# Attention in units of six heads over two PSUM banks

## The diff under test

A unit becomes six heads of one graph over two slots, with the scores of three heads in one bank and of three in the next. TensorE makes the scores of heads in one 32-row group, then those of the next group. Score and turned banks become one pair each instead of two single ones. Bias, maxima, halves and turns work on a whole unit (768 columns); the exponentials keep their size and are spread over two slots. Lags, the slots of the turns of h, and DVE's order within a slot change too.

```diff
 LAYER0_PLAN = dict(
-    weigh=1, exp=1, turn=2, pt=2, pt_lo=3, values=4, close=[7, 11, 15, 19],
-    h=[7, 9, 11, 13], h_lo=[8, 10, 12, 14], stats=[0, 1, 2, 3], eps=4, apply=[5, 6, 7, 8], bias=9, late=1)
+    weigh=0, exp=[1, 2], turn=2, pt=3, pt_lo=3, values=5, close=[8, 12, 16, 20],
+    h=[7, 9, 11, 13], h_lo=[8, 10, 12, 14], stats=[0, 1, 2, 3], eps=4, apply=[5, 6, 7, 8], bias=9)
 LAYER3_PLAN = dict(
-    weigh=1, exp=1, turn=2, pt=2, pt_lo=3, values=4, close=[7, 11, 15, 19],
-    turn_out=[8, 12, 16, 20], out=[9, 13, 17, 21], oT_lo=[9, 13, 17, 21], y=[10, 14, 18, 22],
-    h=[7, 10, 11, 14], h_lo=[8, 11, 12, 15], stats=[0, 1, 2, 3], eps=4, apply=[5, 6, 7, 8], late=1)
+    weigh=0, exp=[1, 2], turn=2, pt=3, pt_lo=3, values=5, close=[8, 12, 16, 20],
+    turn_out=[9, 13, 17, 21], out=[10, 14, 18, 22], oT_lo=[10, 14, 18, 22], y=[11, 15, 19, 23],
+    h=[7, 8, 11, 12], h_lo=[8, 9, 12, 13], stats=[0, 1, 2, 3], eps=4, apply=[5, 6, 7, 8])
...
-    UNITS = SLOTS
-
-    ps_s = [ps(f"ps_s{i}") for i in range(2)]
-    ps_pt = [ps(f"ps_pt{i}") for i in range(2)]
+    UNITS = 2 * G
+    ROWS = HPC // 2
+
+    ps_s, ps_pt = ps("ps_s", ROWS), ps("ps_pt", ROWS)
...
+    def units_due(j, n, lag):
+
+        back, slot = 1, n - lag
+        while slot < 0:
+            back, slot = back + 1, slot + SLOTS
+        return [] if slot % 2 else [(j - back, back, slot // 2)]
...
-            if due(u - 1):
-                pe.wait_ge(scores_taken, u - 1)
-            for c in range(C):
-                last = nc.tensor.matmul(ps_s[n % 2][:, c * P:(c + 1) * P], qT[par][lo:lo + HD, c, g * P:(g + 1) * P],
-                                        kT[par][lo:lo + HD, c, g * P:(g + 1) * P], start=True, stop=True)
+            if due(u):
+                pe.wait_ge(scores_taken, u)
+            for i in range(ROWS):
+                for c in range(C):
+                    lo = HD * (ROWS * (m % 2) + i)
+                    last = nc.tensor.matmul(ps_s[:, i, c * P:(c + 1) * P], qT[par][lo:lo + HD, c, g * P:(g + 1) * P],
+                                            kT[par][lo:lo + HD, c, g * P:(g + 1) * P], start=True, stop=True)
             last.then_inc(scores_done, 1)
...
# TensorE, per slot
-                scores(j - 1, 1, 1 - par, n)
-                q, back, m = lagged(j, n, PLAN["values"])
-                if m % 4 or not PLAN["late"]:
-                    values(q, (par + back) % 2, m)
+                for q, back, m in units_due(j, n, 0):
+                    scores(q, (par + back) % 2, m)
+                of_values = units_due(j, n, PLAN["values"])
+                for q, back, m in of_values:
+                    if m % 2:
+                        values(q, (par + back) % 2, m)
                 for k in pieces(n):
                     project(j, par, k)
-                if m % 4 == 0 and PLAN["late"]:
-                    values(q, (par + back) % 2, m)
+                for q, back, m in of_values:
+                    if m % 2 == 0:
+                        values(q, (par + back) % 2, m)
                 for _, g in due_in(n, PLAN["h"]):
                     ph.turn_h(pe, j + 1, 1 - par, g)
...
# DVE, per slot
-                q, back, m = lagged(j, n, PLAN["weigh"])
-                bias_scores(q, back, (par + back) % 2, m)
                 if not masked:
                     for back, g in due_in(n, PLAN["oT_lo"]):
                         take_oT_lo(j - 1 - back, g)
                     for back, g in due_in(n, PLAN["y"]):
                         take_y(j - 1 - back, g)
+                for back, g in due_in(n, PLAN["close"]):
+                    close(j - 1 - back, (par + 1 + back) % 2, g)
+                for q, back, m in units_due(j, n, PLAN["weigh"]):
+                    bias_scores(q, (par + back) % 2, m)
                 for _, g in due_in(n, PLAN["h_lo"]):
                     ph.take_hT_lo(dve, j + 1, 1 - par, g)
-                for back, g in due_in(n, PLAN["close"]):
-                    close(j - 1 - back, (par + 1 + back) % 2, g)
-                q, _, m = lagged(j, n, PLAN["pt_lo"])
-                take_probs_lo(q, m)
+                for q, _, m in units_due(j, n, PLAN["pt_lo"]):
+                    take_probs_lo(q, m)
```

More of the change, by code:

```diff
@@ L239, in sb, with ps @@
         return self.ctx.enter_context(self.nc.sbuf_tensor(f"{self.name}_{name}", shape, dt))
-    def ps(self, name):
-        return self.ctx.enter_context(self.nc.psum_tensor(f"{self.name}_{name}", [P, 512], F32))
+    def ps(self, name, banks=1):
+        shape = [P, 512] if banks == 1 else [P, banks, 512]
+        return self.ctx.enter_context(self.nc.psum_tensor(f"{self.name}_{name}", shape, F32))
     def sem(self, name):
@@ L521, in attention_phase @@
     v_rest = [sb(f"v_rest{i}", [P, D], F32) for i in range(2)]
[L522 to L526, removed]
+    sc = [sb(f"sc{i}", [P, ROWS, C, P], F32) for i in range(2)]
+    pr = [sb(f"pr{i}", [P, ROWS, C, P], F32) for i in range(2)]
+    pt_hi, pt_lo = ([sb(f"pt_{part}{i}", [P, ROWS, C, P], F16) for i in range(2)] for part in ("hi", "lo"))
+    nm = [sb(f"nm{i}", [P, ROWS, C], F32) for i in range(2)]
     rc = sb("rc", [P, H], F32)
@@ L593, in attention_phase, with six @@
     block = ctx.enter_context(nc.Block())
-    def lagged(j, n, lag):
-        return (j - 1, 1, n - lag) if n >= lag else (j - 2, 2, n - lag + UNITS)
+    def units_due(j, n, lag):
[3 more added lines that the diff above has]
+        return [] if slot % 2 else [(j - back, back, slot // 2)]
+    def six(bank):
+        return bank[:, :, 0:D].rearrange("p i (c n) -> p i c n", c=C)
     @block.sync
@@ L628, in _, with scores @@
     def _(pe):
-        def scores(q, back, par, n):
+        def scores(q, par, m):
             if not real(q):
                 return
-            u, g, lo = UNITS * q + n, n // 4, HD * (n % 4)
-            if n == 0:
+            u, g = UNITS * q + m, m // 2
+            if m == 0:
                 pe.wait_ge(qk_taken, 2 * C * (q + 1))
-            if due(u - 1):
-                pe.wait_ge(scores_taken, u - 1)
-            for c in range(C):
-                last = nc.tensor.matmul(ps_s[n % 2][:, c * P:(c + 1) * P], qT[par][lo:lo + HD, c, g * P:(g + 1) * P],
-                                        kT[par][lo:lo + HD, c, g * P:(g + 1) * P], start=True, stop=True)
+            if due(u):
[5 more added lines that the diff above has]
+                                            kT[par][lo:lo + HD, c, g * P:(g + 1) * P], start=True, stop=True)
             last.then_inc(scores_done, 1)
@@ L668, in project, with turn_probs @@
                 last.then_inc(ph.proj_done, 1)
-        def turn_probs(q, n):
+        def turn_probs(q, m):
             if not real(q):
                 return
[L673 to L678, removed]
+            u = UNITS * q + m
+            pe.wait_ge(exp_done, ROWS * (u + 1))
+            if due(u):
+                pe.wait_ge(pt_lo_done, u)
+            for i in range(ROWS):
+                for c in range(C):
+                    last = nc.tensor.transpose(ps_pt[:, i, c * P:(c + 1) * P], pr[m % 2][:, i, c, :], ph.ident[:])
@@ L679, in turn_probs, with values @@
             last.then_inc(pt_turned, 1)
-        def values(q, par, n):
+        def values(q, par, m):
             if not real(q):
                 return
-            u, g, r = UNITS * q + n, n // 4, n % 4
+            u, g = UNITS * q + m, m // 2
             pe.wait_ge(pt_hi_done, u + 1)
             pe.wait_ge(pt_lo_done, u + 1)
-            if r == 0:
+            if m % 2 == 0:
                 pe.wait_ge(v_lo_done, G * q + g + 1)
-            if r == 0:
                 if due(G * q + g):
@@ L692, in values @@
                     pe.wait_ge(ob_ready, G * q + g)
[L693 to L701, removed]
+            for i in range(ROWS):
+                for c in range(C):
+                    h = HPC * c + ROWS * (m % 2) + i
+                    mm, out = nc.tensor.matmul, ps_o[:, VS * h:VS * h + HD + 1]
+                    hi, mid, lo = (v[par][:, g, VS * h:VS * h + HD + 1] for v in (v_hi, v_mid, v_lo))
+                    mm(out, pt_hi[m % 2][:, i, c, :], hi, start=True, stop=False)
+                    mm(out, pt_hi[m % 2][:, i, c, :], mid, start=False, stop=False)
+                    mm(out, pt_hi[m % 2][:, i, c, :], lo, start=False, stop=False)
+                    mm(out, pt_lo[m % 2][:, i, c, :], hi, start=False, stop=False)
+                    last = mm(out, pt_lo[m % 2][:, i, c, :], mid, start=False, stop=True)
@@ L746, in iteration @@
                         project_out(j - 1 - back, g)
-                q, _, m = lagged(j, n, PLAN["turn"])
-                turn_probs(q, m)
+                for q, _, m in units_due(j, n, PLAN["turn"]):
+                    turn_probs(q, m)
         pipeline(quads, iteration)
@@ L766, in take_qk, with exponentials @@
                                  scale=q_scale if t % 2 == 0 else 1.0).then_inc(qk_taken, 1)
-        def exponentials(q, n):
+        def exponentials(q, m, i):
```

(52 more changed lines are left out.)

## The program it belongs to

```python
# layer 0 (layer 3 is the same with its own bias, without the mask, and with an output projection)
q, k, v = split_heads(h @ Wq + bq), split_heads(h @ Wk + bk), split_heads(h @ Wv + bv)
scores = einsum('bhqd,bhkd->bhqk', q, k) / sqrt(HD) + beta * adj
scores = where(adj > 0, scores, -9e15)
out = einsum('bhqk,bhkd->bhqd', softmax(scores), v)
# layer 3: a = q.k * SCALE + adj; rows whose scores are all 0 give 0; out @ Wo.T + bo
# around each: h = relu(layernorm(x)); x = x + layer(h)
```

## Baseline

| what | value |
|---|---|
| time, median of 3 runs | 3235.02 us |
| the profiled execution: time, span | 3238.93 us, 3237.2 us |
| TensorE matmul busy, whole span | 3083.9 us (95%) |
| DVE, ACT, POOL busy | 76%, 53%, 29% |
| score matmuls (L640), idle of the engine just before | 491.3 us busy, 2.3 us idle |
| layer 0, 300 to 340 us: TensorE busy, granted clock | 40.00 of 40 us, 1.00 |
| layer 3, 2780 to 2830 us: TensorE, DVE, ACT busy | 50.00, 39.82, 29.41 of 50 us |
| DVE split of a turned h (L445), 128x384 | 555 ns |
| DVE L908 with 12 elements, L893 with 384 | 172 ns, 550 ns |

### Profiler output for the unedited kernel

One profiled execution on the slowest core, in us unless ns is written; L12 is line 12 of the kernel. 1 busy time (PEld: TensorE's weight loads), 2 busy tenths in 40 slices (PEclk: granted clock), 3 DMA queues, 4 the chain that ended last, 5 costly groups with the idle time before them and its releaser, 6 DMA issues. The chain is left out here.

```text
span 3237.2 us, 66321 instructions
## 1 busy us (share of the span) xinstructions
PE 3083.9 (95%) x24000; PEld 2666.9 (82%) x24000; DVE 2465.2 (76%) x6286; ACT 1701.4 (53%) x4221; POOL 942.0 (29%) x1021
## 2 busy tenths in 40 slices
PE   7999999999899998799997899999699999999998
PEld 6888888887788887699996798888488888888887
DVE  5777777777588887577777677777688788888876
ACT  5666666665354544244444244433365666656553
POOL 1211211110044444055555045444312222221210
PEclk9999999997899999899998899999799999999996
DMA  2101101101221121222222221112200101011000
GB/s 80 47 24 47 47 24 47 47 29 46 71 69 59 57 68 68 96 98 98 98 99 74 91 69 60 56 60 68 78 24 24 47 24 47 24 36 35 24 27 21
DMA packets 147202, 178.98 MB, mean 55 GB/s; under 512 B 5825, under 2 KB 146881, under 8 KB 146881
## 3 DMA queue, kind: packets, MB, share of 16 engines
q1 hardware_dynamic: 146880, 174.74, 16.5%
HBM read 111.81 MB, written 62.91 MB: 54 GB/s over the span
## 5 line engine op out<-in xcount | busy, mean ns | idle before, releaser
L776 ACT ACTIVATE l_pr<-l_sc,l_nm 128x128 f32<-128x128 f32 x1536 | 501.9, 394 | 55.6 <-DVE l_nm L872 53.5
L640 PE MATMUL l_ps_s<-l_kT,l_qT 32*128 32x128 f32 x3072 | 491.3, 293 | 2.3 <-DVE l_sc L869 2.3
L640 PEld LDWEIGHTS l_ps_s<-l_kT,l_qT 32*128 32x128 f32 x3072 | 391.5, 191 | 93.0 <-issue 79.2
L992 POOL TENSOR_TENSOR l_v_rest<-l_v,l_v_hi 128x384 f32<-128x384 f32 x128 | 113.8, 889 | 957.6 <-ACT l_v_hi L796 957.3
L469 PE MATMUL l_ps_proj<-w_hi,l_hT_hi 128*128 128x384 f32 x960 | 368.8, 384 | 6.6 <-DVE l_lin L1784 4.5
L787 ACT ACTIVATE l_pt_hi<-l_ps_pt 128x384 f16<-128x384 f32 x512 | 247.9, 484 | 234.9 <-PE l_ps_pt L678 234.2
L893 DVE SCALAR_TENSOR_TENSOR l_pt_lo<-l_ps_pt,l_pt_hi 128x384 f16<-128x384 f32 x512 | 281.8, 550 | 65.2 <-ACT l_pt_hi L787 61.5
L471 PE MATMUL l_ps_proj<-w_hi,l_hT_lo 128*128 128x384 f32 x960 | 323.7, 337 | 0.0
L470 PE MATMUL l_ps_proj<-w_lo,l_hT_hi 128*128 128x384 f32 x960 | 323.4, 337 | 0.0
L872 DVE TENSOR_REDUCE l_nm<-l_sc 128x3 f32<-128x384 f32 x512 | 283.2, 553 | 17.5
L460 PE MATMUL l_ps_proj<-l_hT_hi,w_hi 128*128 128x512 f32 x576 | 256.2, 445 | 8.1 <-DVE l_hT_lo L445 6.8
(11 more groups left out here) (289 smaller groups left out, 8903.6 us busy)
## 6 DMA issues: line engine op xcount, KB each, us to landing
l_x<-mid SPq DMA_DIRECT2D x32, 768.0 KB, 4.7
mid<-l_x SPq DMA_DIRECT2D x30, 768.0 KB, 3.8
l_x<-in_x_dram SPq DMA_DIRECT2D x16, 768.0 KB, 4.7
l_adj<-in_adj_dram SPq DMA_DIRECT2D x48, 256.0 KB, 5.0
l1a_x<-mid SPq DMA_DIRECT2D x16, 768.0 KB, 6.9
l1b_x<-mid SPq DMA_DIRECT2D x16, 768.0 KB, 5.6
h_mid<-l1a_cs SPq DMA_DIRECT2D x15, 768.0 KB, 4.8
mid<-l1b_x SPq DMA_DIRECT2D x15, 768.0 KB, 7.1
```

Source lines behind the costliest of these rows:

```text
L640: last = nc.tensor.matmul(ps_s[n % 2][:, c * P:(c + 1) * P], qT[par][lo:lo + HD, c, g * P:(g + 1) * P], kT[par][lo:lo + HD, c, g * P:(g + ...
L776: last = nc.scalar.activation(pr[n % 2][:, c, :], sc[n % 2][:, c, :], ACT.Exp, bias=nm[n % 2][:, c:c + 1])
```

## Forecast, written ahead of the run

The prediction took TensorE, with no free time in both attention stages, to bound the kernel: 3235 - 77 (scores) + 69 (waits for DVE's split) + 14 (clock) + 5 (longer tail) = 3246 us, range 3200 to 3290.

## Measured

Slower: a run takes 0.74% more time than it did.

The changed kernel took 3258.72 us (median of 4 runs, 3256.58 to 3261.5) beside 3234.97 us of the kernel before on the same chip: ratio 1.0074, 95% interval 1.0056 to 1.0091, so 24 us slower. The prediction was 3246 us, slower.

A forecast was written before the change was run, and what follows sets the result against it.

The forecast's parts named there:

- saving on the scores: Both attention stages: 512 groups of score matmuls joined in pairs to 256, saving about 0.30 us each, 77 us in all.
- waits of the turns of h: Layer 3, slots 8 and 12: TensorE waits for DVE's split, some 2.6 + 2.3 us per quad, 69 us in 14 quads.
- only TensorE's own stream and new waits on it count: Both attention stages: TensorE has no free time, its idle time before the score matmuls being 2.3 us in all.
- one change in and out of the 32-row matmuls fewer: Scores, each six-head unit: one entry to and exit from 32-row matmuls is saved, about 0.30 us.
- the step from one row group to the next: Scores, inside a six-head unit: going between row groups is assumed to cost nothing, a condition of the 77 us saving.
- other way: Scores: second row group's loads and matmuls overlap the first's, 0.1 us more per unit, clock holds; about 3205 us; faster 0.36.
- DVE and ACT have room: Both attention stages: these two engines have spare time, unlike TensorE; no size was given.
- The clock, put at 14 us: TensorE in layer 3: idle lowers the granted clock, allowed at 0.5 us for each of 28 stalls, 14 us.
- The sum: Whole kernel: 3235 less 77 saved, plus 69 waits, 14 clock and 5 longer tail, gives 3246 us; slower 0.52.

## Looking back

### Why the prediction was right in direction, and what it mis-sized

The prediction set a saving on the scores against new waits of the turns of h in layer 3, and called the kernel slower, 3246 us; it took 3258.7 us. The main cause of the outcome is that the larger units make TensorE's own work about 160 us shorter, and more than that was given back: TensorE idles 133 us more, chiefly in two new waits on in-order queues, 70.0 us on DVE's split of h and 67.6 us on ACT's exponentials, and loses some 50 us more to the lower clock that follows some of them. Moving DVE's split ahead of the scores' work in layer 3 took the changed kernel from 3258.7 to 3196.7 us; putting both halves of the exponentials in one slot in layer 0 took it to 3201.9 us; with both it took 3141.0 us, 0.9701 of the kernel before (0.9685 to 0.9717). So the two cures returned 118 of the some 184 us that were given back (160 + 24); of the rest some 8 us lie in layer 0 and the others in layer 3.

The 160 us are an estimate from the traces. Idle is a layer's time less TensorE's busy time. While TensorE works at 1.2 GHz its 512-column matmuls start 0.43 us apart instead of 0.23, so 0.46 of that busy time is put down to the clock (in the order of the table 49.8, 100.0, 42.1, 61.9, 119.5, 106.9 and 68.8 us were worked at that clock). What is left is TensorE's own work.

| layer, kernel | time | idle | clock | own work |
|---|---|---|---|---|
| 0, before | 856.4 us | 35.8 us | 23 us | 798 us |
| 0, changed | 845.4 us | 81.2 us | 46 us | 718 us |
| 0, halves of the exponentials together | 784.5 us | 49.1 us | 19 us | 716 us |
| 3, before | 968.2 us | 40.1 us | 28 us | 900 us |
| 3, changed | 1002.0 us | 128.2 us | 55 us | 819 us |
| 3, with both cures | 947.9 us | 75.8 us | 49 us | 823 us |
| 3, and ACT's half of h earlier | 930.5 us | 71.3 us | 32 us | 828 us |

- **That only TensorE's own stream and new waits on it count: right.** In the kernel before, TensorE stood still 0.07 us in 690 us of layer 3. Layers 1 and 2, which the diff leaves alone, took 1412.6 us before and 1412.4 us after.
- **The saving on the scores, put at 77 us: mis-sized, it was about 160 us.** The prediction counted one change in and out of the 32-row matmuls fewer per unit, 0.30 us, and took the step from one row group to the next as free. The 0.30 us held: with all six heads in one row group a unit took 1.53 us where two groups of three took 1.74, and the instruction just ahead of a group, which takes 0.20 us instead of 0.11, pays its 0.09 us once instead of twice. What was left out is that matmuls of two row groups overlap: with two row groups a unit took 1.19 us, 0.34 less. The prediction had such an overlap only in its other way, at 0.1 us. Together that is 0.64 us per unit, 164 us for 256 units, beside the 160 us of the table. With all six heads in one row group the kernel took 3344.8 us, 86 more.
  The Trainium skill, "TensorEngine Tiling (Array Packing)", Tiling Modes, Key Properties, says that a change of the tiling mode drains the engine, while different tiles load and multiply in parallel. The trace agrees with both: 0.30 us for the change, 0.34 us of overlap.
- **The waits of the turns of h in slots 8 and 12 of layer 3, put at 69 us in 28 stalls: right.** The trace has 70.0 us in 29. The chain was read from operations of half the width: add, maximum and absolute maximum were put at 0.98, 0.87 and 0.87 us and measured 0.99, 0.87 and 0.86. With the split ahead of them all but 2.1 us went.
- **"DVE and ACT have room": the step that failed.** ACT was busy 51% of the span, and yet TensorE waited 67.6 us for its exponentials, 48.8 of them in layer 0. Room on average says nothing of order: the second half of the exponentials stood behind copies of v, which themselves wait for DVE to take v, and the scores that should have covered it had become 0.55 us shorter. The order is the larger part: with the scores of a unit 0.34 us longer again (all six heads in one row group) these waits were still 40.3 us. With the halves together layer 0 fell from 845.4 to 784.5 us. That is 71.9 under the 856.4 us of the kernel before; its TensorE's work is shorter by about 80.
- **The clock, put at 14 us: too small, it was about 50 us.** It was to lose 0.5 us per stall. After one wait of 2.66 us the granted clock was 0.66, 0.50 and 0.99 in the next three stretches of 4 us; in 50 us stretches layer 3 stood mostly at 0.93 and layer 0 at 0.97, both at 1.00 before. In layer 0 the cure took away 33.8 us of waits on exponentials (47.0 to 13.2 us) and the layer 60.9 us: nearly as much again as the waits. There the clock returned to 1.00 with TensorE busier than ever.
- **The sum came near by luck, because the errors cancel.** Some 83 us too little saving stands against 68 us of waits that were not seen and some 36 us too little for the clock.

Open: with both cures layer 3 took only 20 us less than before, with a wait of 1.63 us per quad left at the turn of the output. Letting ACT make its half of h earlier as well brought 3127.4 us, with layer 3 38 us under the kernel before, and in place of that wait left one of 1.6 us per quad on the exponentials, behind copies of v as in layer 0. In all of these runs TensorE's own work in layer 3 is 72 to 81 us shorter than before, so what is missing there is idle time and clock. In the last of them layer 3 idles 31 us more than before the change, and 28.7 us of its waits are on exponentials. Whether putting both halves of the exponentials in one slot in layer 3 too brings it back was not run.

### What to carry to other kernels

Where an engine is busy all the time, shortening its work makes every other queue's order matter: list for each of its instructions what the in-order queue that feeds it does just before, in the same slot, and what that waits for. Put the short operation that frees a shared buffer ahead of long ones that have yet to wait for their input. Price a stall of a TensorE that was always busy at up to twice its length, for the clock behind it: in layer 0 here 33.8 us of waits were worth 60.9 us.

### What the runs showed of the hardware

Matmuls that use 32 rows of the array run in part beside those in other rows: twelve records took 1.53 us to the next instruction in one row group and 1.19 us in two, issued three heads after three. And a wait of 1.63 us, in a stream that was otherwise full, was followed by 4 us at little over half the clock (0.58), while idle time of 0.59 us in 50 left it at 1.00. At a granted clock of 0.50 the 512-column matmuls started 0.43 us apart, at 1.00 0.23 us.
